# Half of a routing scatter sent in the routing stage, half during the first expert

**Profiler page.** One profiled execution on the slowest core, in us unless ns is written; L12 is line 12 of the kernel. 1 busy time (PEld: TensorE's weight loads), 2 busy tenths in 40 slices (PEclk: granted clock), 3 DMA queues, 4 the chain that ended last, 5 costly groups with the idle time before them and its releaser, 6 DMA issues. The chain is left out here.

```text
span 2796.2 us, 59197 instructions
## 1 busy us (share of the span) xinstructions
PE 2417.3 (86%) x18056; PEld 1254.7 (45%) x18056; DVE 2027.9 (73%) x4449; ACT 1470.7 (53%) x1981; POOL 1032.1 (37%) x1295
## 2 busy tenths in 40 slices
PE   5729999999999999999999999997306999999991
PEld 2313343343343343343343343325305787888881
DVE  4539998998998998998998999944603555555554
ACT  3312666666666666676666666673102444444433
POOL 5524243242242342342342342433173333322274
PEclk9756999999999999999999999999657999999995
DMA  9999212011011011011011011002322222221154
GB/s 214 214 156 329 78 33 51 16 37 47 16 39 45 16 41 43 16 41 43 16 41 43 16 41 42 2 1 68 110 107 89 75 80 80 74 78 33 31 90 133
DMA packets 184093, 190.29 MB, mean 68 GB/s; under 512 B 37528, under 2 KB 165528, under 8 KB 183704
## 3 DMA queue, kind: packets, MB, share of 16 engines
q1 hardware_dynamic: 151240, 116.37, 17.8%
q0 software_dynamic: 15696, 41.02, 4.7%
q10 hardware_dynamic: 16896, 29.63, 3.6%
HBM read 115.65 MB, written 70.90 MB: 67 GB/s over the span
## 5 line engine op out<-in xcount | busy, mean ns | idle before, releaser
L766 DVE TENSOR_REDUCE part<-mx_ps 128x1 f32<-128x512 f32 (+1 forms) x2048 | 1239.6, 650 | 127.3 <-PE mx_ps L539 101.5
L710 ACT ACTIVATE prob<-sc_ps 128x1024 f32<-128x1024 f32 x1024 | 991.8, 1021 | 463.5 <-PE sc_ps L564 275.7
L539 PE MATMUL mx_ps<-kmax,qop 96*128 96x512 f16 (+3 forms) x2400 | 708.7, 348 | 53.7 <-DMA qop<-scratch_qs 49.3
L576 PE MATMUL acc<-prob,vals 128*32 128x512 f32 x4096 | 545.5, 605 | 6.0 <-POOL prob L837 6.0
L539 PEld LDWEIGHTS mx_ps<-kmax,qop 96*128 96x128 f16 x2400 | 209.1, 97 | 596.5 <-DVE part L766 331.2
L809 POOL TENSOR_SCALAR_AFFINE_SELECT prob<-prob 128x256 f32<-128x256 f32 x256 | 104.3, 407 | 1005.9 <-ACT prob L710 1005.9
L1369 PE MATMUL gu<-xh,half 128*128 128x256 f16 (+1 forms) x3744 | 400.0, 260 | 5.8 <-DVE xh L1472 5.8
L564 PE MATMUL sc_ps<-qop,kexp 97*128 97x512 f16 (+3 forms) x1280 | 360.3, 347 | 4.0 <-ACT joint L710 0.8
L1369 PEld LDWEIGHTS gu<-xh,half 128*128 128x128 f16 x3744 | 329.8, 98 | 47.8 <-issue 13.1
L1490 DVE SCALAR_TENSOR_TENSOR hid<-gu,ball,act_out 128x256 f32<-128x256 f32 (+1 forms) x312 | 140.0, 449 | 268.2 <-ACT act_out L1421 266.5
L561 PE MATMUL sc_ps<-qop,kexp 97*128 97x512 f16 (+3 forms) x1152 | 327.4, 347 | 4.1 <-ACT prob L710 3.3
(11 more groups left out here) (152 smaller groups left out, 2062.0 us busy)
## 6 DMA issues: line engine op xcount, KB each, us to landing
qop<-scratch_qs SPq DMA_DIRECT2D x480, 64.0 KB, 2.3
raw<-in_w ACTq DMA_DIRECT2D x16, 1024.0 KB, 10.5
scratch_xs<-zero POOLq DMA_DIRECT2D x23, 528.0 KB, 14.0
scratch_ys<-zero POOLq DMA_DIRECT2D x22, 512.0 KB, 34.5
xin<-scratch_xs SPq DMA_DIRECT2D x41, 256.0 KB, 2.8
scratch_qs<-stg SPq DMA_DIRECT2D x16, 512.0 KB, 7.2
scratch_vs<-vst SPq DMA_DIRECT2D x32, 256.0 KB, 8.4
raw<-in_wg ACTq DMA_DIRECT2D x8, 1024.0 KB, 5.1
```

Source lines behind the costliest of these rows:

```text
L539: last = nc.tensor.matmul(bank[:, col:col + width], q(cls), kmax[0:NSPLIT, h, run[0] * P:run[0] * P + width], start=True, stop=True, skip_ ...
L576: last = nc.tensor.matmul(acc[32 * h:32 * h + 32, :], vals[:, key_block(c, step), h, :], prob[:, (2 * step + h // 2) % NP, h % 2, :], star ...
L710: nc.scalar.activation(into, sc_ps[:, pair, :, :], ACT.Exp, scale=SCALE).then_inc(exped, 1)
L766: nc.vector.reduce_max(into, mx_ps[:, pos % NM, 0:width], AX).then_inc(slot_free, 1)
```

**Old kernel.**

| | us |
|---|---|
| runs | 2782.70, 2785.47, 2787.51 |
| median | 2785.47 |
| profiled execution, its own time | 2798.07 |
| span of that execution | 2796.2 |
| routing, first instruction to last scatter (about 1986.6 to 2098.7) | 112 |
| experts' stage, first TensorE instruction | 2113.23 |
| TensorE busy from 2014 to 2085 | 0.00 |
| TensorE busy from 2085 to 2180, granted clock | 56.23, 0.76 |
| TensorE busy from 2280 to 2600, granted clock | 302.88, 1.00 |

**Reference program.**

```python
probs = softmax(einsum('bsd,ed->bse', x, router_w))         # 4096 tokens, width 256, 8 experts
token_probs, probs_idx = top_k(probs, 2)                    # two experts for each token
for e in range(8):                                          # weights w1, wg, w2 of expert e
    y = gelu(einsum('bsd,fd->bsf', x, wg) + wgb)            # f = 1024
    h = y * (einsum('bsd,fd->bsf', x, w1) + w1b)
    acc += (einsum('bsf,df->bsd', h, w2) + w2b) * gate_e    # gate is 0 for an expert not chosen
```

**Patch.** The rows that `slots` gives are sorted by the lower and the higher of a token's two experts. The 32 scatters of the lower rows stay in routing; those of the higher rows are the first thing that Pool does in the experts' stage. Expert 0 is always a token's lower expert, so all its rows are there when its blocks begin. SyncE runs the first blocks of expert 0 up to the number `early` (256-row blocks of expert 0 less two, so 1 here), waits until all higher scatters have landed, and goes on. Expert 1's weights are split by ScalarE and VectorE in routing, after expert 0's, and Pool's splits begin with expert 2's. The loads of both experts' weights are issued by SyncE, behind the three constants, and no longer by ScalarE. Expert 0 is given at least 7 units of 128 rows.

```diff
-UNITS = NTOK * 2 // P + 3 * E
+UNITS = NTOK * 2 // P + 3 * E + 4
 # stage_route, sync
             sp.dma_start(count[:, :, :].rearrange("p t e -> p (t e)"), d["c_count"]).then_inc(const_in, 16)
+            load_weights(sp, d, w, 0, 0)
+            load_weights(sp, d, w, 1, 1)
 # stage_route, scalar
-            load_weights(act, d, w, 0, 0)
-            load_weights(act, d, w, 1, 1)
             act.wait_ge(shifted, 1)
             nc.scalar.activation(expd[:, :, :], work[:, :, :], ACT.Exp).then_inc(exped, 1)
-            act.wait_ge(w["in"][0], 48)
-            for n in range(3):
-                last = nc.scalar.activation(w["half"][:, 0, n, 0, :], w["raw"][:, 0, n, :], ACT.Copy)
-            last.then_inc(w["high"], 1)
+            for par in range(2):
+                act.wait_ge(w["in"][par], 48)
+                for n in range(3):
+                    last = nc.scalar.activation(w["half"][:, par, n, 0, :], w["raw"][:, par, n, :], ACT.Copy)
+                last.then_inc(w["high"], 1)
 # stage_route, vector
+            link(V.tensor_scalar(need[:, 0, 0:1], need[:, 0, 0:1], 7.0, None, ALU.max))
...
-                V.tensor_copy(slots[:, k, :], slotf[:, k, :]).then_inc(placed, 1)
-                dve.wait_ge(placed, k + 2)
             for k, op in enumerate((ALU.min, ALU.max)):
                 link(V.tensor_tensor(ends[:, k, :], slotf[:, 0, :], slotf[:, 1, :], op))
-                V.tensor_copy(slots[:, 2 + k, :], ends[:, k, :]).then_inc(placed, 1)
-                dve.wait_ge(placed, k + 4)
+                V.tensor_copy(slots[:, k, :], ends[:, k, :]).then_inc(placed, 1)
+                dve.wait_ge(placed, k + 2)
...
-            dve.wait_ge(w["high"], 1)
-            for n in range(3):
-                last = V.tensor_tensor(w["half"][:, 0, n, 1, :], w["raw"][:, 0, n, :], w["half"][:, 0, n, 0, :], ALU.subtract)
-            last.then_inc(w["low"], 1)
+            for par in range(2):
+                dve.wait_ge(w["high"], par + 1)
+                for n in range(3):
+                    last = V.tensor_tensor(w["half"][:, par, n, 1, :], w["raw"][:, par, n, :], w["half"][:, par, n, 0, :],
+                                           ALU.subtract)
+                last.then_inc(w["low"], 1)
 # stage_route, gpsimd
-            for k in range(2):
-                pool.wait_ge(placed, k + 2)
-                for t in range(NT):
-                    pool.indirect_dma_start(out=g["xs"], out_offset=bass.IndirectOffsetOnAxis(ap=slots[:, k, t:t + 1], axis=0),
-                                            in_=x1[:, t, :], in_offset=None).then_inc(sent, 16)
+            pool.wait_ge(placed, 2)
+            for t in range(NT):
+                pool.indirect_dma_start(out=g["xs"], out_offset=bass.IndirectOffsetOnAxis(ap=slots[:, 0, t:t + 1], axis=0),
+                                        in_=x1[:, t, :], in_offset=None).then_inc(sent, 16)
             pool.wait_ge(bounded, 1)
-            limits["POOL"] = load_bounds(pool, bounds)
-            pool.wait_ge(sent, 16 * 2 * NT)
-            pool.wait_ge(placed, 5)
+            pool.wait_ge(placed, 3)
+            pool.wait_ge(sent, 16 * NT)
 # stage_experts, sync
-            for e in range(E):
+            with sp.Fori(0, limits_of["early"]) as blk:
+                move(blk, BLK)
+            sp.wait_ge(higher_sent, 16 * NT)
+            sp.sem_inc(passed, 1)
+            with sp.Fori(limits_of["early"], limits[1][0]) as blk:
+                move(blk, BLK)
+            with sp.Fori(limits[1][0], limits[2][0]) as blk:
+                move(blk, P)
+            for e in range(1, E):
                 blocks(sp, limits, e, move)
 # stage_experts, gpsimd
-            limits = limits_of["POOL"]
-            for e in range(E - 1):
+            for t in range(NT):
+                pool.indirect_dma_start(out=g["xs"], out_offset=bass.IndirectOffsetOnAxis(ap=slots[:, 1, t:t + 1], axis=0),
+                                        in_=x1[:, t, :], in_offset=None).then_inc(higher_sent, 16)
+            limits = load_bounds(pool, bounds)
+            for e in range(1, E - 1):
```

More of the change, by code:

```diff
@@ L1034, in load_bounds, with load_early @@
     return [0] + his[:-1], mids, his
+def load_early(eng, bounds):
+    return eng.value_load(bounds[0:1, 3 * E:3 * E + 1], min_val=1, max_val=NBLK)
 def stage_route(nc, d, g, w, x1, logits, slots, bounds, starts, limits):
@@ L1093, in _ @@
             sp.dma_start(count[:, :, :].rearrange("p t e -> p (t e)"), d["c_count"]).then_inc(const_in, 16)
+            load_weights(sp, d, w, 0, 0)
+            load_weights(sp, d, w, 1, 1)
             sp.wait_ge(bounded, 1)
             limits["SP"] = load_bounds(sp, bounds)
+            limits["early"] = load_early(sp, bounds)
         @block.scalar
         def _(act):
-            load_weights(act, d, w, 0, 0)
-            load_weights(act, d, w, 1, 1)
             act.wait_ge(shifted, 1)
             nc.scalar.activation(expd[:, :, :], work[:, :, :], ACT.Exp).then_inc(exped, 1)
-            act.wait_ge(w["in"][0], 48)
-            for n in range(3):
-                last = nc.scalar.activation(w["half"][:, 0, n, 0, :], w["raw"][:, 0, n, :], ACT.Copy)
-            last.then_inc(w["high"], 1)
+            for par in range(2):
[3 more added lines that the diff above has]
+                last.then_inc(w["high"], 1)
             act.wait_ge(bounded, 1)
@@ L1212, in _ @@
             aside(V.tensor_copy(bounds[:, 2 * E:3 * E], whole[:, :]))
+            aside(V.tensor_scalar(bounds[:, 3 * E:3 * E + 1], whole[:, 0:1], -2.0, None, ALU.add))
             dve.wait_ge(own, links[0])
@@ L1296, in stage_experts @@
         lower_in = sem("e_lower_in")
+        higher_sent = sem("e_higher_sent")
         block = ctx.enter_context(nc.Block())
@@ L1460, in _ @@
             pool.wait_ge(y_out, limits[0][E - 1] * 16 + 16)
+            pool.wait_ge(higher_sent, 16 * NT)
             pool.sem_inc(passed_w, 1)
@@ L1463, in _ @@
                 pool.indirect_dma_start(out=x1[:, t, 0:C], out_offset=None, in_=g["ys"],
-                                        in_offset=bass.IndirectOffsetOnAxis(ap=slots[:, 2, t:t + 1], axis=0),
+                                        in_offset=bass.IndirectOffsetOnAxis(ap=slots[:, 0, t:t + 1], axis=0),
                                         compute_op=ALU.add).then_inc(lower_in, 16)
@@ L1545, in _ @@
                 pool.indirect_dma_start(out=yb[:, t, :], out_offset=None, in_=g["ys"],
-                                        in_offset=bass.IndirectOffsetOnAxis(ap=slots[:, 3, t:t + 1], axis=0)
+                                        in_offset=bass.IndirectOffsetOnAxis(ap=slots[:, 1, t:t + 1], axis=0)
                                         ).then_inc(higher_in[t // QT], 16)
@@ L1605, in build @@
         logits = sb("logits", [P, NT, E], F32)
-        slots = sb("slots", [P, 4, NT], U32)
-        bounds = sb("bounds", [P, 3 * E], I32)
+        slots = sb("slots", [P, 2, NT], U32)
+        bounds = sb("bounds", [P, 3 * E + 1], I32)
         starts = sb("starts", [P, NBLK + 2], I32)
```

**Estimate beforehand.** TensorE was taken to wait for routing, whose longest part is Pool's row of 64 scatters. Scatters, loads and block 0, less what was given back, made 52 us; 4 off left 48 us saved: 2737 us, range 2727 to 2755.

**Outcome.** Run time went down by 1.6%.

| | before | after |
|---|---|---|
| median of 4 runs, us | 2784.27 | 2739.27 |
| lowest and highest, us | 2782.7, 2787.51 | 2733.89, 2742.83 |
| span of the profiled execution, us | 2796.2 | 2740.2 |

The ratio is 0.9835, with a 95% interval of 0.9813 to 0.9857: faster by 46 us (40 to 52). The medians differ by 45.0 us, the two profiled spans by 56.0 us. Those 11 us between the two readings turn out to matter.

What follows compares the result with a forecast made beforehand.

Steps and rivals of the forecast that it cites:

- Half of the scatters, 42.4 us, less 1.3 us for the later start: Routing on Pool: half of the scatters' 84.8 us leaves the path, 42.4 us; they start some 1.3 us later.
- 3 us given back: Routing: three more VectorE subtractions lie beside the remaining scatters, each then 1.90 us and not 0.97; 3 us lost.
- 6.5 us from the loads that leave ScalarE: Routing: without weight loads in ScalarE's queue, VectorE's idle 7.71 us before the softmax's sum shrinks to about 1.
- 7.5 us from block 0: Block 0: a 7.87 us VectorE subtraction inside Pool's split of expert 1 goes with that split; 7.5 us saved.
- 4 us off for a short hold of TensorE and a slower VectorE: Blocks 0 to 2: 32 higher scatters at 1.75 us take 56 us, close to the limit of about 60; 4 us lost.
- The strongest rival: Pool and VectorE block each other: 32 scatters need 118 us, TensorE stands 60 us at block 3; 2795 us; slower 0.03.

**Why the prediction held, and which of its terms did not.**

The forecast was 2737 us, 48 us less, by five terms; the medians fell 45.0 us, to 2739.27. The main cause is the one that was named: half of the 64 indirect DMAs on Pool (the scatters), those for each token's higher expert, left the path between the router's logits and the first expert block. With this part alone, loads and split as before, the ratio was 0.9881, 33 us (28 to 38), and in the trace the stretch from the logits to the first block fell from 129.46 to 90.24 us, 39.2 us. The other terms, one by one:

- *Half of the scatters, 42.4 us, less 1.3 us for the later start.* It held in the trace of the kernel with this part alone: 41.2 us less of scatters (84.82 to 43.58), the first one 0.9 us later, and 1.1 us more from the last one to the first block, 39.2 us in all where 41.1 were forecast. Those 1.1 us need not be the change's: the same stretch took 15.36 and 16.42 us in two traces of the changed kernel. The timed 33 us came out lower than the trace, and why was not found.
- *3 us given back, because VectorE's subtractions slow more scatters.* It held: a scatter takes 1.90 us beside one of VectorE's 2048-wide subtractions, which split weights, and 0.97 else, with few exceptions. With only expert 1's split moved into routing, the 64 scatters were busy 68.4 us and not 65.6, and the kernel was 3.3 us slower.
- *6.5 us from the loads that leave ScalarE.* It held: with the loads alone moved, the wait ahead of the softmax's sum was 0.74 us instead of 7.71, and the kernel 6.4 us faster.
- *7.5 us from block 0 (expert 0's first), since Pool's split of expert 1's weights into fp16 parts is no longer there to hold up a VectorE subtraction for 7.87 us.* This step failed. With the loads alone moved, Pool's split ran beside block 0 as before, and no subtraction took over 0.92 us; block 0 took 19.42 us, not 29.36. With the split alone moved, the kernel was slower, not faster. The 7.87 us belong to one execution: the profiled one took 2798.07 us, and none of the 32 timed ones of the same kernel over 2789.52. A single long instruction in a single trace was read as a cost of the kernel, though its six like splits, for experts 2 to 7, stood in the same trace without such a wait. The term should have been nothing: blocks 0 to 2 took 53.61 us with that split beside block 0 and 53.81 with it moved into routing.
- *4 us off for a short hold of TensorE and a slower VectorE, from a pace of 1.75 us for each scatter of the second half.* This step was mis-sized too. The 32 scatters that run in the experts' stage took 0.974 us each, 1.27 us from one to the next, most of them beside a VectorE that is busy for 25.0 us of the 54 of blocks 0 to 2; they were issued by 2099.54, and block 2 ended at 2122.76. SyncE waited 9.1 us for them, inside block 1, its next load was issued 6.05 us after the last of them had ended, and blocks 1 and 2 took 17.10 us each, as before. The error was to scale the slowing by VectorE's busy share. It came from subtractions of 2.2 us that fill VectorE; in blocks 0 to 2 only 10.0 of the 25.0 busy us are subtractions of two SBUF arrays, 24 of about 0.4 us, and of the 14 scatters that overlapped one, 12 ran at full speed and two took 1.04 and 1.08 us. Why the short ones cost so little is not shown.

The two misses have opposite signs, 7.5 us too much and 4 us too little, and so the sum stayed within 3 us of the measured time: that closeness is luck. The main term, 41.1 us forecast and 39.2 in the trace, is not. The strongest rival, Pool and VectorE holding each other up until TensorE stands at block 3, did not happen: 3.7 us for a scatter were needed, 1.27 were measured, and block 3 took 10.71 us as against 10.70 before.

The Trainium skill's page GPSIMD Engine Reference says in its section Key points that Pool shares its SBUF interfaces with VectorE, and that VectorE's instructions with two SBUF inputs contend with it. The traces agree for the long subtractions, which have two: 0.97 us becomes 1.90. For the scatters beside expert 0's short subtractions the measured 0.974 us decides, and the contention is nearly nothing. Beside Pool's own subtractions it is plain again: with the loads alone moved, VectorE's short subtractions took up to 0.92 us during Pool's split and 0.41 after it.

**What to carry to other kernels.**

A row of indirect DMAs that the next stage needs only in part can be sorted by when its rows are first read; here half of it left the path and nothing waited for it that set the time. Ahead of moving other work into the stage that is on the path, ask what it does to the engine that sets that path: expert 1's split cost 0.7 us of block 2 on Pool, and 2.8 us of slower scatters in routing. And before a single long instruction of a trace is entered in a sum, compare it with its likes, and the profiled execution's own time with the timed median.

**What the runs showed of the hardware.**

- An indirect scatter of 128 rows on Pool took 0.97 us, and 1.90 us beside a VectorE subtraction of 128 x 2048 elements (2.2 us each), in every trace (the first of such a row up to 2.12). In the changed kernel 14 scatters overlapped a subtraction of 128 x 256 (0.41 us); 12 of them took 0.97 us, the others 1.04 and 1.08. In the kernel before, two scatters that overlapped a two-input VectorE instruction of 128 x 432 (0.61 us) took 0.97 and 1.36 us.
- One VectorE subtraction of 128 x 256 once took 7.87 us, to 2130.11, just after Pool's row of 24 subtractions had ended at 2129.82. Pool made 45 more such rows in this trace and six others, and no other VectorE subtraction of that line took over 0.94 us. That the long one waited for Pool's row is read from the two ends alone; what would make it do so once was not found.
